# A Mamba, linear-attention and expert block on eight cores: identity matmuls that sum in PSUM become accumulating fp32 transposes

### What does this kernel compute?

```python
# mamba: per token t, 256 channels, 16 states
h = exp(dt_t * A) * h + dt_t * B_t * x_t
y_t = sum_over_states(h * C_t)
y = (y + Dp * xc) * silu(z);  out = y @ out_proj_w.T      # + residual
# attention layer, per token: q, k, v of 16 heads x 8
scores = sum_e q[h, e] * k[g, e]                           # 16 x 16
o[h, e] = sum_g softmax(scores)[h, g] * v[g, e]
x1 = x + o @ Wo;  then 8 gated experts on the normalized x1
```

### Which lines change?

- y: instead of two identity matmuls of 512 columns per state, eight 128 x 128 transposes that accumulate in PSUM; y is then token-major, z too. After gating, y is turned back by eight transposes ("yt") and copied by ScalarE, then projected.
- scores on TensorE: 16 accumulating transposes leave the sum key-pair-major; ScalarE copies it ("st"), two transposes bring it back ("back").
- probability x value on TensorE: 16 accumulating transposes leave o already feature-major; a tile that VectorE summed gets one transpose ("ot"). The reciprocal totals are spread by ScalarE ("rw"), turned by four transposes and copied ("rt"), and VectorE multiplies in feature-major form.
- The one state that GpSimd added itself goes to TensorE. Some semaphores are merged, some waits are put at the later step that needs them, and all five step lists have a new order.

```diff
-POOL_U, POOL_Y = taken(POOL_PLAN, "u"), taken(POOL_PLAN, "y")
+POOL_U = taken(POOL_PLAN, "u")
...
+            def add_turned(out, src, start, stop):
+                return pe.matmul(out, src, ident, start=start, stop=stop, is_transpose=True)
...
                 if step == "z":
-                    mm(bank[:, s.z_bank[h], :], in_w[:, P * (HALVES + h):P * (HALVES + h + 1)],
-                       s.m_nT[:, CONV - 1:CONV - 1 + TOK]).then_inc(s_zp.sem, 1)
+                    for c in (2 * h, 2 * h + 1):
+                        ins = mm(bank[:, s.z_bank[h], HALVES * P * (c % 2):HALVES * P * (c % 2 + 1)],
+                                 s.m_nT[:, CONV - 1 + P * c:CONV - 1 + P * (c + 1)], in_w[:, P * HALVES:2 * P * HALVES])
...
                 if step == "skip":
-                    for h in range(HALVES):
-                        mm(bank[:, low + h, :], skip_w[:, h, :], s.xc[:, h, :], True, False)
+                    for c in range(TILES):
+                        for h in range(HALVES):
+                            mm(y_of(s, c, h), s.xc[:, h, P * c:P * (c + 1)], skip_w[:, h, :], (c % 2, h) == (0, 0), False)
...
                 if step == "y":
-                    for h in range(HALVES):
-                        ins = mm(bank[:, low + h, :], ident, weighed[:, k % 2, h, :], False, k == STATE - 1)
+                    for c in range(TILES):
+                        for h in range(HALVES):
+                            ins = add_turned(y_of(s, c, h), weighed[:, k % 2, h, P * c:P * (c + 1)], False,
+                                             k == STATE - 1 and (c % 2, h) == (1, HALVES - 1))
                     ins.then_inc(s_y.sem, 1)
+                if step == "yt":
+                    for h in range(HALVES):
+                        for c in range(TILES):
+                            ins = pe.transpose(bank[:, low + h, P * c:P * (c + 1)],
+                                               s.y_tok[:, c, P * h:P * (h + 1)], ident)
+                        ins.then_inc(s_yt.sem, 1)
...
                 if step == "score":
-                    for e in range(HD):
-                        ins = mm(score_of(b, s, p, c), ident,
-                                 s.products[:, c, PAIRS * e:PAIRS * (e + 1)], e == 0, e == HD - 1)
+                    for j in range(PAIRS // P):
+                        for e in range(HD):
+                            ins = add_turned(turned_scores(b, s, p, c)[:, P * j:P * (j + 1)],
+                                             s.products[:, c, PAIRS * e + P * j:PAIRS * e + P * (j + 1)],
+                                             e == 0, e == HD - 1)
+                    ins.then_inc(s["scores_summed"].sem, 1)
+                if step == "back":
+                    for j in range(PAIRS // P):
+                        ins = pe.transpose(score_of(b, s, p, c)[:, P * j:P * (j + 1)],
+                                           s.products[:, c, P * j:P * (j + 1)], ident)
...
                 if step == "sum":
                     for g in range(H):
-                        ins = mm(bank[:, s.sum_bank[p], D * c:D * (c + 1)], ident, s.products[:, c, D * g:D * (g + 1)],
-                                 g == 0, g == H - 1)
+                        ins = add_turned(out, s.products[:, c, D * g:D * (g + 1)], g == 0, g == H - 1)
-                if step == "o":
-                    turn(low, s.o).then_inc(s["o_turned"].sem, 1)
+                if step == "ot":
+                    pe.transpose(out, s.o[:, c, :], ident).then_inc(s["o_summed"].sem, 1)
+                if step == "rt":
+                    for n in range(TILES):
+                        ins = pe.transpose(bank[:, s.x1_bank[p], P * n:P * (n + 1)],
+                                           s.rec_spread[:, P * n:P * (n + 1)], ident)
...
                 if step == "o":                                   # VectorE
-                    link(dve, s.steps, dve.reciprocal(s.rec[:, :], s.rec[:, :]))
...
+                    dve.tensor_tensor(s.oT, bank[:, s.o_bank[p], :], s.rec_spread, ALU.mult) \
+                        .then_inc(s["oT_ready"].sem, 1)
```

More of the change, by code:

```diff
@@ L49 @@
+a1.qk:1 a1.qk:2 a0.rstd2 a1.rstd_ln a1.pv:1 a0.xx1 a1.pv:2 a0.share:2 a0.share:3 a0.share:4 l0.rstd l0.xb a1.rstd2
+a1.xx1 a1.share:0 a1.share:1 a1.share:2 a1.share:3 a1.share:5 a1.share:7 l1.rstd l0.out_rstd c0.rstd c0.rstd_ln l1.xb
+c0.qk:2 c0.qk:3 l1.out_rstd c0.pv:0 c1.rstd c1.rstd_ln c0.pv:1 c1.qk:2 c1.qk:3 c0.rstd2 c1.pv:0 c1.pv:1 c1.pv:3 c0.xx1
+c0.share:3 c0.share:5 c0.share:7 c1.rstd2 c1.xx1 c1.share:0 c1.share:1 c1.share:2 c1.share:3 c1.share:5
 """
 VECTOR_PLAN = """
-m0.norm m0.taps m1.norm m0.taps1 m0.rows m0.weights m0.xc:0 m0.xc:1 m0.bc m1.xc:0 m0.z:0 m0.z:1 m0.s:0 m0.s:1
@@ L52 @@
[L52 to L65, removed]
+m0.norm m0.taps m0.weights m1.norm m0.taps1 m0.rows m0.xc:0 m0.xc:1 m0.z:0 m0.bc m0.z:1 m0.bc_low m1.xc:0 m0.s:0 m0.s:1
+m0.dt:0 m0.dt:1 m0.u:0 m0.u:1 m0.bx:0 m1.xc:1 m0.scan:0 m1.z:0 m0.bx:1 m0.scan:1 m1.z:1 m0.bx:2 m0.scan:2 m0.scan:3
@@ new lines @@
+m1.bc m0.scan:4 m1.s:0 m0.bx:5 m0.scan:5 m0.scan:6 m1.dt:0 m0.scan:7 m1.s:1 m0.bx:8 m0.scan:8 m1.dt:1 m0.scan:9
+m0.scan:10 m0.bx:11 m0.scan:11 m0.scan:12 m1.u:0 m0.scan:13 m0.bx:14 m0.scan:14 m0.scan:15 m1.bc_low m1.scan:0 m1.bx:1
+m1.scan:1 m1.scan:2 m0.gate m1.scan:3 m1.bx:4 m1.scan:4 a0.norm m1.scan:5 m1.scan:6 m1.bx:7 m1.scan:7 m0.rows_low
+m1.scan:8 m1.scan:9 m1.bx:10 m1.scan:10 m1.scan:11 m1.scan:12 m1.bx:13 m1.scan:13 a0.qk:0 m1.scan:14 m1.scan:15
+a0.score:0 a0.qk:1 a0.shift:0 m1.gate a0.score:1 a0.shift:1 a0.score:2 a0.shift:2 a1.norm a0.score:3 a0.pv:1 a0.shift:3
@@ new lines @@
+a0.sum:1 a0.total a0.pv:3 a0.rec a0.sum:2 a1.qk:0 a0.o a1.score:0 a1.score:1 a0.norm2 a1.shift:0 a1.shift:1 a0.logits
+a0.gate a1.qk:3 a1.shift:2 a1.score:3 a1.shift:3 a1.pv:0 a1.total a1.pv:3 a1.rec a1.sum:1 a1.sum:3 a1.o a0.y:0 a0.y:1
+l0.norm a1.norm2 a1.logits a1.gate a1.gated:0 a1.gated:1 l0.k a1.gated:2 l0.q l0.k_rstd a1.gated:7 l0.v a1.y:0 a1.y:1
+l0.kv l1.norm l0.out l0.xl c0.norm l1.k l1.k_rstd l1.q l1.v c0.qk:0 c0.qk:1 l1.kv c0.score:1 c0.shift:0 l1.out
+c0.shift:1 l1.xl c0.shift:2 c1.norm c0.shift:3 c0.pv:2 c0.pv:3 c0.total c0.sum:2 c0.sum:3 c0.rec c1.qk:0 c0.o c1.qk:1
@@ L66 @@
+c1.score:1 c0.norm2 c1.shift:0 c1.shift:1 c0.logits c1.score:3 c0.gate c1.shift:2 c1.shift:3 c1.sum:0 c1.total c1.pv:2
+c1.rec c1.sum:2 c1.sum:3 c1.o c1.norm2 c0.y:0 c0.y:1 c1.logits c1.gate c1.gated:0 c1.gated:1 c1.gated:3 c1.gated:7
+c1.y:0 c1.y:1
 """
 SCALAR_PLAN = """
-m0.nrm m0.nT m0.tap m1.nrm m0.rows_hi m1.nT m0.conv:0 m0.conv:1 m1.tap:0 m1.tap:1 m0.dt_low m0.bc m0.z:0 m0.z:1
-m1.conv:0 m0.abs:0 m0.bc_mid m0.abs:1 m0.exp:0 m1.z:0 m0.exp:1 m1.conv:1 m0.s2:0 m0.s2:1 m0.rates m0.decay:0 m1.z:1
@@ L70 @@
[L70 to L74, removed]
@@ new lines @@
+m0.bc_mid m0.abs:0 m1.conv:0 m0.abs:1 m0.exp:0 m0.exp:1 m0.s2:0 m0.s2:1 m1.conv:1 m0.rates m0.rows_mid m0.decay:0
+m0.decay:1 m0.bt m0.ut:0 m1.z:0 m1.z:1 m0.ut:1 m0.bu:3 m0.bu:4 m0.decay:2 m0.decay:3 m1.bc m1.dt_low m0.bu:6 m0.decay:4
+m1.abs:0 m1.exp:0 m0.decay:5 m0.decay:6 m1.abs:1 m1.s2:0 m1.exp:1 m0.bu:7 m0.decay:7 m0.decay:8 m0.bu:9 m0.bu:10
+m1.s2:1 m0.gains m0.decay:9 m0.decay:10 m0.bu:12 m0.bu:13 m0.decay:11 m0.decay:12 m1.bc_mid m0.bu:15 m1.bt m0.decay:13
+m0.decay:14 m1.ut:0 m1.ut:1 m1.bu:0 m0.decay:15 m1.decay:0 m1.bu:2 m1.bu:3 m1.decay:1 m1.decay:2 m1.bu:5 m1.decay:3
@@ new lines @@
+l0.nrm l0.nT a1.gate l0.k_exp l0.q_exp l0.k_sq a1.gated:3 a1.gated:4 a1.gated:5 a1.gated:6 l0.kvo l1.nrm l1.nT l1.k_exp
+l1.q_exp c0.scaled l1.k_sq c0.hT c0.lat c0.q c0.k c0.v c0.st:0 l1.kvo c0.prob:0 c0.prob:1 c0.st:2 c0.nrm c0.st:3
+c0.prob:2 c0.prob:3 c1.scaled c1.hT c1.q c1.lat c1.k c1.nrm c0.rw c0.rt c1.v c0.x1 c0.squares c1.st:0 c0.x1T c1.prob:0
+c1.prob:1 c0.gate c1.st:2 c0.gated:0 c0.gated:1 c1.prob:2 c1.prob:3 c0.gated:2 c0.gated:3 c0.gated:4 c0.gated:5
+c0.gated:6 c1.rw c1.rt c0.gated:7 c1.x1 c1.squares c1.x1T c1.gate c1.gated:2 c1.gated:4 c1.gated:5 c1.gated:6
@@ L84 @@
 """
 TENSOR_PLAN = """
[L86 to L100, removed]
@@ L101 @@
-c1.expert:6 c1.expert:7 c1.share:4 c1.share:6 c1.share:7
+m0.turn m0.bias:0 m0.z:0 m0.xi m0.conv:0 m1.turn m0.z:1 m1.xi:0 m0.xp m1.xi:1 m0.dt:0 m0.dt:1 m1.z:0 m0.b:0 m0.bt
+m0.ut:0 m0.b:1 m1.z:1 m0.ut:1 m0.skip m1.xp m0.b:2 m0.but:3 m0.y:0 m0.but:4 m1.dt:0 m0.y:1 m0.y:2 m1.dt:1 m0.b:5 m0.y:3
+m0.but:6 m0.but:7 m0.y:4 m0.b:8 m0.y:5 m0.y:6 m0.but:9 m0.but:10 m0.y:7 m0.y:8 m1.bt m0.b:11 m0.y:9 m0.but:12 m0.y:10
+m0.but:13 m1.ut:0 m0.b:14 m1.ut:1 m0.y:11 m0.y:12 m0.but:15 m0.y:13 m1.but:0 m0.y:14 m1.b:1 m1.skip m1.but:2 m0.y:15
@@ new lines @@
+m1.but:3 m1.y:0 m1.y:1 m0.yt m1.b:4 m0.out m1.y:2 m1.y:3 m1.but:5 m1.but:6 m1.b:7 m1.y:4 m1.y:5 m1.but:8 a0.turn
+m1.but:9 a0.q m1.y:6 m1.y:7 m1.b:10 a0.lat a0.k m1.but:11 m1.y:8 m1.y:9 m1.but:12 m1.b:13 m1.y:10 m1.y:11 m1.y:12
+m1.but:14 m1.but:15 m1.y:13 m1.y:14 m1.y:15 m1.yt a0.v m1.out a1.turn a1.q a0.sum:0 a1.lat a1.k a0.sum:3 a0.rt a0.ot:1
```

(112 more changed lines are left out.)

194 lines of the change are left out of this document (97 added, 97 removed).

### What does the profiler show before the change?

One profiled execution on the slowest core, in us unless ns is written; L12 is line 12 of the kernel. 1 busy time (PEld: TensorE's weight loads), 2 busy tenths in 40 slices (PEclk: granted clock), 3 DMA queues, 4 the chain that ended last, 5 costly groups with the idle time before them and its releaser, 6 DMA issues. The chain is left out here.

```text
span 325.2 us, 4164 instructions; the slowest of 8 cores (322.0 to 325.2 us)
## 1 busy us (share of the span) xinstructions
PE 270.9 (83%) x1380; PEld 179.6 (55%) x1380; DVE 261.9 (81%) x397; ACT 190.1 (58%) x450; POOL 213.1 (66%) x127
## 2 busy tenths in 40 slices
PE   8974689889788899977687998778588897999895
PEld 3331244444354444632484896668256796889583
DVE  5535989999999999999994599975639799999551
ACT  2598779989869789761224862454265105526453
POOL 2335046787868898798980899217733963699574
PEclk9996659999999999999997999999959999999999
DMA  6803102343203333400000000000000000000002
GB/s 137 247 1 94 41 12 74 78 97 99 68 33 99 65 99 95 92 8 2 0 0 2 0 1 2 0 0 3 0 0 2 0 0 2 1 2 1 0 3 65
DMA packets 8341, 12.37 MB, mean 38 GB/s; under 512 B 950, under 2 KB 3638, under 8 KB 8192
## 3 DMA queue, kind: packets, MB, share of 16 engines
q1 hardware_dynamic: 8320, 12.11, 14.5%
HBM read 11.52 MB, written 0.59 MB: 37 GB/s over the span
## 5 line engine op out<-in xcount | busy, mean ns | idle before, releaser
L650 POOL TENSOR_TENSOR weighed<-hs,c_sb 128x1024 f32<-128x1024 f32 x32 | 77.8, 2440 | 32.4 <-DVE hs L846 28.9
L1248 PE MATMUL bank<-q_arena,early 128*128 128x128 f32 (+2 forms) x376 | 78.1, 359 | 10.7 <-DVE q_arena L788 5.8
L846 DVE TENSOR_TENSOR_SCAN hs<-d_a,bank 128x1024 f32<-128x1024 f32 x32 | 72.4, 2279 | 2.1 <-POOL weighed L650 1.3
L1248 PE MATMUL bank<-weighed,early 128*128 128x512 f32 x124 | 59.7, 606 | 8.9 <-POOL weighed L650 8.0
L1248 PEld LDWEIGHTS bank<-q_arena,early 128*128 128x128 f32 x376 | 53.5, 193 | 23.3 <-issue 12.5
L1248 PEld LDWEIGHTS bank<-late,q_arena 128*128 128x128 f32 x388 | 47.5, 195 | 8.8 <-issue 3.4
L1248 PE MATMUL bank<-late,q_arena 128*128 128x128 f32 (+1 forms) x388 | 49.3, 278 | 2.7 <-ACT q_arena L1224 1.6
L1125 ACT ACTIVATE d_a<-q_arena,middle 128x511 f32<-128x511 f32 x64 | 42.1, 710 | 8.9 <-DVE hs L846 6.6
L1248 PEld LDWEIGHTS bank<-weighed,early 128*128 128x128 f32 x124 | 21.5, 189 | 35.2 <-POOL weighed L650 17.8
L1237 ACT ACTIVATE q_arena<-bank,q_gate 128x128 f32<-128x128 f32 x96 | 26.2, 390 | 14.2 <-PE bank L1248 12.8
L1143 ACT ACTIVATE b_u<-q_arena 128x256 f32<-128x256 f32 x80 | 33.6, 494 | 1.0 <-PE bank L1373 0.9
(11 more groups left out here) (165 smaller groups left out, 404.7 us busy)
## 6 DMA issues: line engine op xcount, KB each, us to landing
c_sb<-c_rows SPq DMA_DIRECT2D x32, 256.0 KB, 3.3
late<-in_late SPq DMA_DIRECT2D x1, 1061.0 KB
q_xin<-in_x SPq DMA_DIRECT2D x2, 256.0 KB, 5.4
out<-q_xa SPq DMA_DIRECT2D x4, 128.0 KB, 1.9
rows<-in_rows SPq DMA_DIRECT2D x1, 336.0 KB, 9.2
early<-in_early SPq DMA_DIRECT2D x1, 325.0 KB, 4.8
middle<-in_middle SPq DMA_DIRECT2D x1, 273.0 KB, 6.9
conv_in_w<-in_conv_w SPq DMA_DIRECT2D x1, 256.0 KB, 6.6
```

What stands on the lines that cost most here:

```text
L650: pool.tensor_tensor(weighed[:, k % 2, :, :], hs[:, k % 2, :, :], c_sb[:, k % C_SLOTS, None, :].broadcast_to([P, HALVES, TOK]), ALU.mult) \
L846: dve.tensor_tensor_scan(hs[:, k % 2, :, :].rearrange("p h t -> p (h t)"), d_a[:, k % 2, :, :].rearrange("p h t -> p (h t)"), input_of(g). ...
L1248: return pe.matmul(out, lhsT, rhs, start=start, stop=stop)
```

### What were the times without the change?

| | |
|---|---|
| time, median of 3 runs | 328.55 us (327.27 to 329.4) |
| profiled execution, span | 325.2 us on the slowest core (322.0 to 325.2 over the eight) |
| TensorE (PE) busy | 270.9 us, 83% |
| TensorE weight load (PEld) | 179.6 us, 55% |
| VectorE (DVE) | 261.9 us, 81% |
| GpSimd (POOL) | 213.1 us, 66% |
| ScalarE (ACT) | 190.1 us, 58% |
| PEclk, tenths, first 20 slices of 8.1 us | 99966599999999999999 |
| PEclk, tenths, last 20 slices | 97999999959999999999 |

### What happened to the run time?

Run time went up by 0.96%.

The changed kernel takes 331.44 us (331.27 to 331.54, 4 runs) against 328.52 us before: ratio 1.0096, 95% interval 1.0065 to 1.0127. It is slower by about 1%, where 320 us was forecast. In the later runs part of the cores showed 0.81 of TensorE's clock for 100 us and more, a level that neither of the first two traces has; where that is so, spans are compared only among cores that show the two levels 0.5 and 1.0 (1.2 and 2.4 GHz) alone.

What follows compares the result with a forecast made beforehand. VectorE was taken to pace the scan stage, with TensorE and VectorE both near full in the attentions. From 328.5 us, 1 us in the scan stage and 7.5 us in the attentions come off, giving 320 us, range 312 to 336.

Steps and rivals of the forecast that it cites:

- the term of 7.5 us gained in the attentions: Attention stages: somewhat over a third of TensorE's 20 us saving shortens the kernel, VectorE being nearly as full: 7.5 us.
- the 20 us that TensorE was to save there: Attention stages: seven value sums save 11 us, six scores 5, the output chain about 1 for each of four attentions.
- The clock as the way to slower, priced at 336 us: Scan stage: almost only transposes halve TensorE's clock, 20 states add 11 us, attention gains largely eaten; three chances in ten.
- the 4.2 that were set against a pace of 3.65: Scan stage at half clock: a state with turned input and y needs 4.2 us of TensorE against a 3.65 us pace.
- The terms of TensorE's saving: TensorE: y falls from 1.9 to 1.05 us per state, 27 us over 32; value sums and scores from 3.7 to about 2.1.
- One microsecond gained in the scan stage: Scan stage: of TensorE's 27 us saving hardly any is on the path, since VectorE keeps its scans; 1 us taken.
- the 8.5 us forecast: Whole kernel: total gain, 7.5 us from the attentions plus 1 us from the scan stage.

### Why was the prediction wrong?

The forecast was 320 us, 2.6% faster; the change made the kernel 1.0% slower (331.44 against 328.52 us). The main cause: the new lists of steps put VectorE instructions, all but one of them with two SBUF inputs, under running GpSimd instructions, where they are held until GpSimd ends. This stretched VectorE's instructions by 13.2 to 14.1 us per core (1.8 to 1.9 before). With the stretching in linear attention alone taken away (5.0 us of it, by letting one input come from PSUM), the same change takes 325.3 us, 0.984 of before (0.9784 to 0.9897) instead of 1.0096.

- The failed step is the term of 7.5 us gained in the attentions, somewhat over a third of the 20 us that TensorE was to save there. It let VectorE's work stay as long as it was and priced the new order of all five lists at nothing, without a reason. The scan stage, up to the gate of Mamba's second sequence, ended 0.6 us earlier than before (156.2 against 156.8 us, medians over the cores); the kernel's last VectorE addition ended 4.8 us later (325.6 against 320.8 us). The scans do keep their 2.28 us, but other VectorE instructions that the change left alone took up to 3.43 us instead of 0.34, according to what GpSimd was doing. The Trainium skill, "SBUF — State Buffer", section "SBUF: two separate sides", says that a VectorE instruction with two SBUF inputs and a GpSimd instruction that reads SBUF exclude each other for a whole instruction; the traces agree for VectorE behind GpSimd: 3.43 us with two SBUF inputs, 0.34 us with one in PSUM, under the same GpSimd multiply of 4.1 us.
- What one stretch costs was more than its length. xl, the last step of linear attention, is on the chain; its 3.1 us of delay left TensorE idle for 4.5 us, where 1.35 us remain without the stretch. The clock fell to half for 10.2 us on the profiled core, and the projections behind took twice as long. With xl alone reading PSUM, two cores of one run, one with such a drop and one without, took 326.5 and 322.1 us.
- The clock as the way to slower, priced at 336 us: the place was wrong. It was to come in the scan stage, from transposes alone. The clock did fall there (26 to 33 us at half on the eight cores, 0 to 6 before), but beside idle times of TensorE (on the profiled core, for example, it was idle from 61.3 to 64.9 us and the clock fell at 62.6 us), and the scan stage did not end later. At half clock 24 transposes in a row took 5.4 us, so the sixteen of a state take about 3.6 us, not the 4.2 that were set against a pace of 3.65. Where a drop is shown to have cost time it was in the last attention, behind xl. That the transposes' gain is given back through the clock is refuted: with ordinary matmuls in their place, and a higher clock, the kernel took 356 us. So it was luck that 331 us lies inside the stated range of 312 to 336 us: the upper end came from this rival, and the time came from something else.
- The terms of TensorE's saving: y 1.23 us per state (forecast 1.05; the clock was partly at half), a sum 2.2 us (2.1). The mechanism was right and the size nearly so. All y together went from 59.7 to 39.5 us, 20 us less where 27 were forecast; the forecast also counted a saving for 32 states, though TensorE had added only 31 before.
- One microsecond gained in the scan stage: 0.6 us were, with VectorE stretched there too (8.4 us of the stretching lie before 80 us on the profiled core, about 4.5 of them in the scan stage). What removing that would bring was not tried. With the old lists and y alone by transposes the kernel was 1.85% slower: the turn back of y and its copies stand in TensorE's list, and the clock was lower as well; the shares of the two stay open. The forecast had no term for the turn back; with the new lists the scan stage ends at 156.2 us, with the old ones at 161.2 us, so the new lists hide it at least in part.
- The gain in attention does exist: with xl and the key norm not stretched, the kernel's last addition ends 4.5 us earlier than before (316.3 against 320.8 us, medians over cores that show only the two levels of the clock). The sign and about half the size of the 8.5 us forecast hold for that kernel, not for the one that was predicted.

### What carries over to other kernels?

A change that reorders the engines' lists moves every pair of overlapping instructions, so "this engine's work is unchanged" has to be checked for what each instruction will overlap with: list VectorE's instructions with two SBUF inputs and see what GpSimd runs then. Giving such an instruction one PSUM input, where its producer reads PSUM anyway, cost next to nothing here (0.35 us for the instruction that writes that input, 0.34 before) and freed it. And look at what a delay on the chain does to the engine behind it: when TensorE idles, the microseconds that follow can run at half the clock (10.2 us here, and one such drop cost 4.3 us between two cores that were level before it).
